# Another order for the last row loads, block turns and down matmuls of a routed two-layer kernel

**Trace summary.** One profiled execution on the slowest core, in us unless ns is written; L12 is line 12 of the kernel. 1 busy time (PEld: TensorE's weight loads), 2 busy tenths in 40 slices (PEclk: granted clock), 3 DMA queues, 4 the chain that ended last, 5 costly groups with the idle time before them and its releaser, 6 DMA issues.

```text
span 785.2 us, 12764 instructions
## 1 busy us (share of the span) xinstructions
PE 766.5 (98%) x3884; PEld 654.4 (83%) x3885; DVE 512.5 (65%) x940; ACT 227.9 (29%) x422; POOL 254.4 (32%) x325
## 2 busy tenths in 40 slices
PE   6899999979999999999999999999999999999997
PEld 6688888767788888888888888889999999999996
DVE  7788899973365777755464554786666666757632
ACT  4222333422121321112212122333443433433411
POOL 2555543300053000044343000075354343453342
PEclk9999999999999999999999999999999999999999
DMA  8332652580101101088999201257665755756422
GB/s 291 114 127 95 175 148 94 154 233 23 40 4 46 40 1 42 4 228 236 266 252 252 67 1 39 72 212 248 206 180 170 219 168 160 217 157 206 128 73 74
DMA packets 99120, 107.19 MB, mean 137 GB/s; under 512 B 20398, under 2 KB 76718, under 8 KB 99088
## 3 DMA queue, kind: packets, MB, share of 16 engines
q0 software_dynamic: 18896, 57.72, 23.4%
q1 hardware_dynamic: 80192, 49.07, 22.2%
HBM read 75.16 MB, written 35.28 MB: 141 GB/s over the span
## 4 chain that ended last, share of the span: by engine, by line
PE 91%; DVE 5%; DMA 1%; issue 1%; POOL 1%; ACT 0%; SPq 0%; DVEq 0%; POOLq 0%; ACTq 0%
PE ps L1315 29%; PE ps L1428 21%; PE ps L1346 15%; PE ps L1251 11%; PE ps L1441 11%; PE ps L1241 2%; DVE area_b L742 1%; PE ps L1357 1%; DMA rows<-xh_rows 1%; DVE area_a L742 1%; DVE ps L868 1%; PE ps L1373 0%; POOL acc L444 0%; PE ps L1224 0%; PE ps L1263 0%
## 5 line engine op out<-in xcount | busy, mean ns | idle before, releaser
L1315 PE MATMUL ps<-area_b,area_a 128*128 128x512 f32 x1032 | 244.7, 393 | 4.0 <-ACT area_b L571 3.5
L1315 PEld LDWEIGHTS ps<-area_b,area_a 128*128 128x128 f32 x1032 | 195.2, 190 | 46.1 <-ACT area_b L571 4.0
L1428 PE MATMUL ps<-area_a 128*128 (+5 forms) x1152 | 173.7, 308 | 0.0
L1428 PEld LDWEIGHTS ps<-area_a 128*128 128x128 f32 (+1 forms) x1152 | 168.3, 180 | 5.6
L1346 PE MATMUL ps<-area_a 128*128 128x512 f32 x528 | 126.9, 389 | 0.0
L1346 PEld LDWEIGHTS ps<-area_a 128*128 128x128 f32 x528 | 99.0, 188 | 21.0 <-DVE area_a L742 0.4
L1251 PE MATMUL ps<-area_a,area_b 128*128 x456 | 114.7, 400 | 1.8 <-ACT area_b L571 1.0
L957 DVE TENSOR_TENSOR acc<-acc,ps 128x512 f32<-128x512 f32 x176 | 114.9, 682 | 0.0
L987 DVE TENSOR_TENSOR gated<-gated,ps 128x512 f32<-128x512 f32 x44 | 30.2, 687 | 120.2 <-PE ps L1315 120.2
L1251 PEld LDWEIGHTS ps<-area_a,area_b 128*128 128x128 f32 x456 | 82.8, 188 | 19.3 <-issue 2.7
L1441 PE MATMUL ps<-area_b 128*128 (+2 forms) x360 | 88.8, 395 | 0.0
(11 more groups left out here) (160 smaller groups left out, 665.7 us busy)
## 6 DMA issues: line engine op xcount, KB each, us to landing
g_rows<-rows SPq DMA_DIRECT2D x160, 64.0 KB, 3.0
rows<-g_rows POOLq DMA_DIRECT2D x40, 256.0 KB, 5.3
raw_u<-in_L_ffn_w_up_gate SPq DMA_DIRECT2D x32, 256.0 KB, 3.7
raw_u<-n_L_ffn_shared_w_up_gate SPq DMA_DIRECT2D x22, 256.0 KB, 3.6
acc<-in_ctx SPq DMA_DIRECT2D x4, 1024.0 KB, 8.8
acc<-xh_rows SPq DMA_DIRECT2D x4, 1024.0 KB, 10.1
raw_d<-in_L_ffn_w_down SPq DMA_DIRECT2D x16, 256.0 KB, 4.6
acc<-xh_rows SPq DMA_DIRECT2D x12, 256.0 KB, 4.5
```

Of the source, the lines that this page charges most:

```text
L1315: mm = pe.matmul(ps[:, g, :], weights[:, g, w, k, :], h2_t[:, b, m, k, :], start=(i == 0), stop=(i == 3 * KD - 1))
L1428: mm = pe.matmul(ps[0:m, g, 0:n], up_w[:, c, g, w, k, 0:m], g_t[:, e % 2, a, k, t0 * P:t1 * P], start=(i == 0), stop=(i == 3 * KD - 1))
```

**Starting point.**

| what | before |
| --- | --- |
| median of 3 runs | 788.48 us (787.15 to 788.64) |
| the profiled execution: time, span | 787.27 us, 785.2 us |
| TensorE matmul busy | 766.5 us (98%) |
| VectorE, ScalarE, GpSimd busy | 512.5, 227.9, 254.4 us |
| mean granted TensorE clock | 0.995 |
| ScalarE copy of a 128x512 tile from PSUM (L571) | 596 ns |
| VectorE subtraction of a 128x512 tile (L742) | 659 ns |
| issue to landing of a 256 KB quarter of an h2 block, median | 4.6 us |
| TensorE waits between 128 and 190 us | 3.5 us for ScalarE (L571), 0.8 and 0.5 us for VectorE (L742) |

**Reference program.**

```python
# x: (4, 512, 512) = 2048 tokens of D=512, fp32
x = x + xattn(_layernorm(x), ids, ctx)     # each token goes to 1 of 4 gated MLPs by its id, F=512
h = _layernorm(x)
x = x + _moe_routed(h, router, w_up_gate, w_down) + _shared_mlp(h, sh_up_gate, sh_down)
# routed: top 2 of 8 experts, capacity 640, width 352; shared: width 1408
# gated MLP: silu(h @ gate) * (h @ up) @ down
```

**Modification.** It moves instructions and adds or removes no arithmetic. On SyncE the x1 rows of blocks 2 and 1 are issued ahead of the h2 rows of block 3, and the x1 rows of block 3 wait until the first tile of h2 block 3 has been turned. On ScalarE the high parts of tiles 12 and 13 move from block 2 of the first chunk to the end of block 1, and those of 14 and 15 from behind the copy of `gated` to ahead of it; on VectorE the low parts of 14 and 15 move from the end of block 2 to directly behind the product with `gated`. In the last sorted steps the turn of tile 9 moves behind `lo_a1`, and `hi_h2(8)` behind ScalarE's last step. At the end of the kernel, tile 3's last down chunk is issued ahead of tile 4's first two.

```diff
--- before.py
+++ after.py
@@ -53,7 +53,7 @@
 
 def turns_of(n):
 
-    return (((), ()), ((), ()), ((12, 13), (14, 15)))[n] if isinstance(n, int) and n < 3 else ((), ())
+    return (((), ()), ((), (12, 13)), ((14, 15), ()))[n] if isinstance(n, int) and n < 3 else ((), ())
 
 
 def routed_block_program(nc, x, ids, ctx_w, router, w_ug, w_dn, sh_ug, sh_dn, out):
@@ -370,11 +370,12 @@
             load_h2(2)
             hold(s_tt, 2 * BT)
             load_x1(0)
-            hold(s_x1, GT)
-            load_h2(3)
-            load_x1(1)
             hold(s_tt, 3 * BT)
             load_x1(2)
+            hold(s_x1, GT)
+            load_x1(1)
+            load_h2(3)
+            hold(s_tt, 3 * BT + 1)
             load_x1(3)
 
             sp.dma_start(tok_f[:, :].unsqueeze(2), xh_rows.rearrange("(t p) d -> p t d", p=P)[:, :, D:D + 1],
@@ -611,8 +612,8 @@
             for i in range(-2, GT - 1):
                 act_step(i)
             hi_h2(7)
+            act_step(GT - 1)
             hi_h2(8)
-            act_step(GT - 1)
             hi_h2(9)
             hi_h2(10)
 
@@ -967,14 +968,14 @@
                 if isinstance(n, int) and n == 0:
                     lo_h2(10)
                     lo_h2(11)
+                if isinstance(n, int) and n == 2:
+                    lo_h2(14)
+                    lo_h2(15)
 
             def h2_late(n):
                 if isinstance(n, int) and n == 1:
                     turn_h2(12)
                     turn_h2(13)
-                if isinstance(n, int) and n == 2:
-                    lo_h2(14)
-                    lo_h2(15)
 
             def dve_block(j, b, first, last):
                 n = j * NB + b
@@ -1105,9 +1106,9 @@
             x1_of(GT - 2)
             stats_x1(GT - 2)
             lo_h2(7)
-            turn_h2(9)
             norm_x1(GT - 2)
             lo_a1(GT - 1)
+            turn_h2(9)
             lo_h2(8)
             turn_h2(10)
             lo_h2(9)
@@ -1478,8 +1479,8 @@
             early_down(2)
             early_down(3)
             late_down(2)
+            late_down(3)
             early_down(4)
-            late_down(3)
             late_down(4)
```

**Estimate beforehand.** The prediction took TensorE to bound the kernel: 788.5 - 5.8 (block 3's gap and clock) - 0.5 (last store) = 782.2 us, set at 782.6 with some weight on the low clock; range 780.4 to 785.8.

**Outcome.** New time over old: 0.9949, so faster.

The change takes the median of 7 runs from 789.04 to 784.90 us; the ratio is 0.9949 with a 95% interval of 0.9937 to 0.9962, which is 4.0 us less (3.0 to 5.0). The forecast was 782.6 us with a range of 780.4 to 785.8.

A forecast was written before the change was run, and what follows sets the result against it.

The forecast's parts named there:

- Where it acts: TensorE's one long gap, before block 3 of the first shared chunk, and the 0.50 clock behind it, costing about 7.3 us.
- The shorter chain: From block 3's landing, TensorE starts at +4.9 us and its second pass at +6.2 instead of +9.1; about 2.9 us off.
- The clock: Behind the gap before block 3 the granted clock was expected to stay up, giving back some 3.4 us more.
- The landing: Rows of block 3 should land about 0.8 us earlier, as the x1 loads no longer travel beside them.
- two effects against this without a price: Before block 3's landing: x1 loads meet the last scatter, issued at 156.16; tile 9's moved turn probably pushes it back.
- The strongest rival: x1 loads hold up the last scatter by 4 us or more; gap and low clock stay; about 789.5 us; slower: 0.05.
- The moved turn: The moved turn of tile 9 probably leaves VectorE idle for 0.7 us and pushes the last scatter back.
- The tail: At the kernel's end, tile 3 done earlier frees GpSimd; the last store waits only for its own product: about 0.5 us.
- 5.8: Lost microseconds expected to return around block 3, with TensorE waiting about 1.5 us instead of 5.1 and the clock up.
- the case of a low clock: If the clock falls all the same behind block 3's gap, 3.5 to 4 us return instead of about 5.8.
- 7.3 us of loss before: Cost of the gap and slow clock at block 3, against about 5.5 us at full clock and without waits.
- 1.5 us that stay: TensorE's remaining wait at block 3 after the change, about 1.5 us instead of 5.1.

**Why the prediction was right, and where it missed.**

Block 3 is the last block of 512 tokens in the first chunk of the shared MLP. Its h2 rows count as landed when VectorE starts their first turn, and distances are counted from block 0's first matmul in the same trace.

**The main cause.** The gain, 4.0 us by the times (ratio 0.9949, 0.9937 to 0.9962), comes mainly from the chain between the landing of the last h2 rows and the first shared matmuls over them; in the trace this is 4.04 us, and the end of the kernel gives 0.57 us. With only the four tiles' copies reordered the kernel took 783.6 us against 788.4 (0.9942, 0.9925 to 0.9958). In that kernel TensorE starts 5.00 us behind the first turn, where it was 6.59, and the granted clock stays at 1.00, where it fell to 0.50.

**Where it acts: right.** The prediction took TensorE's one long gap, 3.55 us ahead of block 3, and the slow clock behind it as the place. From the moment TensorE was free to block 3's down products it was 12.78 us before and 8.12 us after, 4.66 us less; the two spans differ by 3.9.

**The shorter chain: right to about 0.1 us.** It forecast the first matmul at landing + 4.9 us and measured 5.01. ScalarE's copies of the last two tiles no longer stand behind the copy of `gated`, which itself stands behind VectorE's product. The second pass was put at landing + 6.2; the trace shows all 24 matmuls without a wait longer than a matmul, while before the second pass began at landing + 9.13. How to read this: the row of TensorE names ScalarE as what ended its wait, but ScalarE's last copies took only 1.07 us for both. What they waited for in program order, an unrelated copy that itself needed another engine, was the cost. The low parts moved on VectorE in the same step, and no run tells the two shares apart.

**The clock: right in kind, too large in size.** The prediction expected the clock to stay up and counted 3.4 us for it. The kernel before with extra matmuls in both of the gap's parts took 2.2 us less (0.9972, 0.9961 to 0.9982), and in its trace the block took 2.0 us less at an unchanged chain. The 3.4 was too large because part of the slow block was hidden: with the clock up, the first four matmuls end sooner and TensorE then waits longer for the low parts, 1.34 us instead of 0.47 in the trace with only the first part of the gap filled. The rest of the 3.40 us by which the changed kernel's block 3 is shorter, 1.4 us, is left to the earlier low parts. The price of the clock has an open end: with only the first part filled, five of ten executions took 788.1 to 789.1 us, no less than the kernel before, though their mean granted clock was 0.998 to 1.000.

Nor did the clock stay up as fully in every execution as in the profiled one. Five of the changed kernel's seven executions have a mean granted clock of 0.997 or 0.998 (784.47 to 785.75 us), the other two 0.999 (783.39 and 784.22 us); the kernel before has 0.994 to 0.997, and the kernel with only the reordered copies and the new end has 0.999 or 1.000 in all five. So some of the slow clock probably came back in those executions; no trace of them shows where. The Trainium skill says in "TensorE: Matmul & The Clock Gate", section "Part 1: The HAM clock gate", that the throttled state is the default and that activity releases the throttle. The traces agree: 0.50 behind gaps of 3.55 and 4.23 us, 1.00 behind gaps of 1.60, 1.80, 2.29 and 2.57 us and behind the filled one.

**The landing: wrong, and the step that failed.** The prediction said that the rows of block 3 should land about 0.8 us earlier, because the x1 loads no longer travel beside them, and named two effects against this without a price. They landed 0.94 us later behind block 0's start. The h2 loads did become quicker, 7.59 us from first issue to first turn instead of 8.44, but they were issued 1.8 us later. The two x1 loads now move while the last tile is being scattered, and the h2 loads must wait until that scatter has landed: 3.45 us behind its start instead of 2.25. The scatter itself started 0.59 us later. In the windows of 150 to 160 us, before and then after, the last figure is what the DMA moved in GB/s:

```profile
150.00:160.00 10.00, 10.00 (x46) 8.15 (x45) 8.30 (x16) 4.52 (x9) 2.12 (x3) 1.00 0.08 15
```

```profile
150.00:160.00 10.00, 9.73 (x43) 7.53 (x41) 8.66 (x16) 4.81 (x9) 2.70 (x4) 1.00 0.65 220
```

A quiet stretch in which the scatter travelled alone was filled with 2 MB of loads. With only the load order changed, the rows landed 0.71 us later and the time was that of before (788.47 against 788.42, ratio 0.9993 to 1.0012). The strongest rival was this very mechanism with 4 us or more of delay; it was there, with 1.2. The Trainium skill's page "DMA: Bandwidth & Descriptors", section "Latency and other measured facts", says that the fixed cost of a transfer is dominated by the round trip to memory and grows with the load on it; the direction agrees with these traces, and no run here separates it from waiting for the DMA engines themselves.

**The moved turn: half seen.** The prediction had VectorE idle for 0.7 us and the scatter pushed back; VectorE waits 0.71 us there, and the scatter moved from 5.53 to 6.12 us behind block 0. What it did not have is that the same delay holds up the product with `gated` of block 0. TensorE waits 0.27 us for it, and a weight load in the group ahead starts 0.26 us late; together TensorE becomes free for block 3 0.62 us later. With the turn put back the wait was gone, but only 0.3 us of it reached block 3's down products, since the landing still bounded them. The times of that kernel (median 783.24 us against 784.90) allow more, and the size stays open.

**The tail: right.** The prediction gave about 0.5 us to the last store. From the start of the last 27 down matmuls to the end the kernel took 11.09 us before and 10.52 after, and 10.52 in each of the two other traces with this order against 11.03 to 11.09 in the four others without it. GpSimd's store of tile 3 no longer stands in the way of tile 4's.

**The sum.** Forecast: 5.8 + 0.5 = 6.3 us, cut to 5.9 for the case of a low clock. By the two traces it was 4.04 + 0.57 = 4.6, by the times 4.0. The 5.8 is 7.3 us of loss before less 1.5 us that stay, and that difference holds. The two parts that the prediction names for it do not add up to it: waits of 1.5 us instead of 5.1 and 3.4 us of clock make 7.0. The waits in the trace of before were 3.55 + 0.47 = 4.0 us; the 1.1 us more would fit what the first four matmuls lost to the slow clock, which the 3.4 holds already. The 1.8 us between 5.8 and 4.04 are these: the gap was to be 1.5 us and was 2.29, the block was to take 5.5 us and took 5.83, and 0.62 us were lost ahead of both. The gap and the 0.62 us go back to the late landing and the moved turn. Without these two parts of the change the kernel took 5.4 us less than before (782.5 against 787.7; 0.9932, 0.9918 to 0.9945), close to the forecast; its interval and that of the whole change overlap.

**What to carry to other kernels.**

When a transfer's landing starts a chain over three engines, write out what each engine does in program order between the landing and the consumer, and take everything out of it that waits for something else: here a new place for four tiles' copies on ScalarE and VectorE, two of them ahead of an unrelated copy, gave 4.6 us, while loading the data in another order gave nothing. Before you move a load into a quiet stretch, look for the small store that travels there and that a later load waits for. A gap on TensorE that lets the clock fall costs more than its length (here 2.0 us more in the trace behind a gap of 3.55 us), so price the gap and the slow stretch behind it together, and subtract what the slow stretch hides.

**What the runs showed of the hardware.**

- Gaps of 1.60, 1.80, 2.29 and 2.57 us left the granted clock at 1.00 in their traces; gaps of 3.55 and 4.23 us brought it to 0.50. In the kernel before it was still 0.50 at 178 to 180 us, with TensorE at work from 173.44 on but for 0.47 us, and 0.95 in the window from 180 to 182.6.
- The scatter of one tile by GpSimd let the dependent load issue 2.25 to 2.27 us after its start in the five traces with the DMA otherwise quiet, and 3.45, 3.47 and 3.59 us after it with 2 MB of row loads in flight.
- Loading h2 block 3 took 8.09 to 8.44 us from first issue to first turn in the five traces with x1 loads behind it, and 7.59 to 7.94 us in the three with nothing behind it, about 0.5 us less on average.
